# Whole-row qkv weights on a second DMA queue, and the first two groups projected chunk by chunk

**Profile.** One profiled execution on the slowest core, in us unless ns is written; L12 is line 12 of the kernel. 1 busy time (PEld: TensorE's weight loads), 2 busy tenths in 40 slices (PEclk: granted clock), 3 DMA queues, 4 the chain that ended last, 5 costly groups with the idle time before them and its releaser, 6 DMA issues.

```text
span 91.2 us, 1739 instructions; the slowest of 8 cores (89.4 to 91.2 us)
## 1 busy us (share of the span) xinstructions
PE 78.1 (86%) x600; PEld 59.5 (65%) x600; DVE 66.2 (73%) x117; ACT 54.0 (59%) x129; POOL 52.8 (58%) x88
## 2 busy tenths in 40 slices
PE   4976249999999999797799999999999999999700
PEld 1212035585688467585688799888898898887500
DVE  1234095699999999999989999429394367857770
ACT  5111565989969869943562675748520965795140
POOL 4230269689599829447826237696804218699650
PEclk9999975999999999999999999999999999999999
DMA  1969898100878910000000000000000000003306
GB/s 34 215 185 209 268 380 283 37 0 0 139 77 144 149 18 4 0 4 7 0 0 0 0 0 7 0 0 0 0 0 7 0 0 0 0 0 122 115 14 216
DMA packets 5736, 6.01 MB, mean 66 GB/s; under 512 B 352, under 2 KB 5216, under 8 KB 5728
## 3 DMA queue, kind: packets, MB, share of 16 engines
q1 hardware_dynamic: 4400, 4.72, 17.8%
q0 software_dynamic: 1328, 1.18, 9.6%
HBM read 6.03 MB, written 1.05 MB: 78 GB/s over the span
## 4 chain that ended last, share of the span: by engine, by line
PE 48%; POOL 11%; DVE 10%; issue 9%; DMA 9%; ACT 6%; SPq 3%; POOLq 1%; DVEq 0%; ACTq 0%
PE ps L441 9%; PE ps L438 9%; DMA xT_in<-x_t 9%; PE ps L455 7%; PE ps L334 4%; PE ps L375 3%; POOL h_l L1067 3%; POOL y_l L1058 3%; DVE cum_kv L784 2%; PE ps L276 2%; PE ps L277 2%; PE ps L370 2%; PE ps L369 2%; PE ps L280 2%; DVE rec L796 2%
## 5 line engine op out<-in xcount | busy, mean ns | idle before, releaser
L796 DVE RECIPROCAL rec<-cum_w 128x256 f32<-128x256 f32 x8 | 13.8, 1731 | 0.0
L1067 POOL TENSOR_TENSOR h_l<-h,h_h 128x512 f16<-128x512 f32 x8 | 9.6, 1215 | 4.6 <-ACT h_h L627 4.6
L856 DVE SCALAR_TENSOR_TENSOR h<-ps,sil_gate 128x512 f32<-128x512 f32 x12 | 8.2, 683 | 5.6 <-PE ps L441 5.6
L620 ACT ACTIVATE sil_gate<-ps 128x512 f32<-128x512 f32 x12 | 7.2, 596 | 7.0 <-PE ps L441 6.8
L441 PE MATMUL ps<-x1T_l,gate_w 128*128 128x256 f16 x48 | 9.2, 273 | 0.0
L441 PE MATMUL ps<-x1T_l,up_w 128*128 128x256 f16 x48 | 9.2, 273 | 0.0
L438 PE MATMUL ps<-x1T_h,up_w 128*128 128x256 f16 x48 | 9.2, 273 | 0.0
L438 PE MATMUL ps<-x1T_h,gate_w 128*128 128x256 f16 x48 | 9.2, 273 | 0.0
L369 PE MATMUL ps<-y_h,swi_hi 128*128 128x256 f16 x32 | 7.6, 273 | 0.6 <-ACT y_h L601 0.6
L455 PE MATMUL ps<-down_w,h_l 128*128 128x256 f16 x48 | 7.5, 273 | 0.3 <-POOL h_l L1067 0.3
L370 PE MATMUL ps<-y_h,swi_lo 128*128 128x256 f16 x32 | 7.6, 272 | 0.0
(11 more groups left out here) (113 smaller groups left out, 224.0 us busy)
## 6 DMA issues: line engine op xcount, KB each, us to landing
x_in<-x SPq DMA_DIRECT2D x4, 256.0 KB, 7.8
qkv_st<-w_qkv_t SPq DMA_DIRECT2D x3, 256.0 KB, 4.7
xT_in<-x_t SPq DMA_DIRECT2D x3, 256.0 KB, 8.6
out<-o_sb SPq DMA_DIRECT2D x3, 256.0 KB, 2.2
swi_st<-w_swiglu_t SPq DMA_DIRECT2D x1, 512.0 KB, 8.7
gate_w<-w_gate_t POOLq DMA_DIRECT2D x1, 384.0 KB, 5.3
up_w<-w_up_t POOLq DMA_DIRECT2D x1, 384.0 KB, 6.8
down_w<-w_down_t POOLq DMA_DIRECT2D x1, 384.0 KB, 5.4
```

Of the source, the lines that this page charges most:

```text
L620: nc.scalar.activation(sil_gate[:, g % 2, jp], halves(GU_BANKS[k][0]), ACT.Silu, scale=DEQ).then_inc(silgate_ready, 1)
L796: nc.vector.reciprocal(rec[:, g % 2, c, :], cum_w[:, g, c, :]).then_inc(rec_ready, 1)
L856: nc.vector.scalar_tensor_tensor(h[:, g % 2, jp], halves(GU_BANKS[k][1]), DEQ, sil_gate[:, g % 2, jp], ALU.mult, ALU.mult).then_inc(h_read ...
L1067: nc.gpsimd.tensor_sub(h_l[:, g % 2, 2 * jp:2 * jp + 2, :], h[:, g % 2, jp], h_h[:, g % 2, 2 * jp:2 * jp + 2, :]).then_inc(h_lo_pool, 1)
```

**Starting point.**

- time, median of 3 runs: 94.42 us (93.55 to 95.43)
- span of the profiled execution, slowest core: 91.2 us (cores 89.4 to 91.2)
- TensorE (PE) busy: 78.1 us, 86%
- VectorE (DVE) busy: 66.2 us, 73%
- ScalarE (ACT) busy: 54.0 us, 59%
- GpSimd (POOL) busy: 52.8 us, 58%
- DMA: 6.01 MB, mean 66 GB/s

**Reference program.**

```python
qkv = einsum('btd,ed->bte', rms_norm(x), w_qkv)
q, k, v = split(qkv, 3, axis=-1)
w = exp(rms_norm(k))
kv = cumsum(w * v, axis=1)
w = cumsum(w, axis=1)
y = sigmoid(rms_norm(q)) * kv / (w + 1e-06)
u, g = split(einsum('bte,fe->btf', y, w_swiglu), 2, axis=-1)
a = x + einsum('btd,ed->bte', u * silu(g), w_out)
x1 = layernorm(x + a)
h = silu(x1 @ wg.T) * (x1 @ wu.T)      # wg, wu, wd: integers / 127, hidden width 768
out = layernorm(x1 + h @ wd.T)
```

**Patch.** The qkv weights are loaded as whole rows of one chunk (q, k and v together, 384 KB) by two transfers that ScalarE issues as its first instructions, no longer as three parts on SyncE's queue. Transposed x comes as half of the tokens (groups 0 and 1) by chunk, and then the other half in one transfer, behind x of groups 0 and 1 and ahead of the swiglu weights. TensorE projects q and k of both groups over chunk 0 ahead of chunk 1, and v of both groups before the first transposes. The order of the transposes, two PSUM banks of the projections and that of tq are other ones, one more warm-up matmul runs, and the splits of x and v go by chunk; the low parts of x of groups 0 and 1 are all made by GpSimd, where VectorE made those of group 1. Nothing behind the third group's projections is reordered on TensorE.

```diff
-WARM_UP = 8
+WARM_UP = 9
+FIRST = SEQ // 2
-QK_BANKS = ((0, 1), (6, 7), (0, 1), (0, 1))
-V_BANKS = (2, 2, 2, 1)
-W_BANK, KV_BANK, TQ_BANK = 3, 4, 5
+QK_BANKS = ((0, 1), (6, 7), (1, 0), (0, 1))
+V_BANKS = (2, 5, 2, 1)
+W_BANK, KV_BANK = 3, 4
+TQ_BANKS = (0, 5, 5, 5)
...
         # SyncE
-            sp.dma_start(xT_in[:, 0, rows(0)], by_chunk(x_t)[:, 0, rows(0)]).then_inc(first_xT_loaded, 16)
-            load_qkv("qk0", slice(0, 1), QK)
-            sp.dma_start(xT_in[:, 1, rows(0)], by_chunk(x_t)[:, 1, rows(0)]).then_inc(xT_loaded[0], 16)
-            load_qkv("qk1", slice(1, 2), QK)
-            load_x(0)
-            load_qkv("v", slice(0, KC), V)
-            load_xT(1)
+            load_xT(0)          # xT_in[:, c, 0:FIRST]
+            load_xT(1)
+            load_x(0)
+            load_x(1)
+            load_xT_late()      # xT_in[:, :, FIRST:SEQ]
             sp.dma_start(swi_st[:, :, :], by_chunk(w_swiglu_t)).then_inc(w_in["swi"], 16)
-            load_xT(2)
-            load_x(1)
-            load_xT(3)
+            load_x(2)
             sp.dma_start(wo_st[:, :, :], by_chunk(w_out_t)).then_inc(w_in["wo"], 16)
-            load_x(2)
             load_x(3)
...
         # TensorE
+            def stage_a_qk_chunk(c, tiles):
+                pe.wait_ge(xT_hi, c + 1)
+                pe.wait_ge(qk_hi_done, c + 1)
+                for n in tiles:
+                    part(n)
+                pe.wait_ge(qk_lo_done, c + 1)
+                for n in tiles:
+                    part(n, low_w=True)
+                pe.wait_ge(xT_lo, TT * c + tiles[-1] // TT + 1)
+                for n in tiles:
+                    last = part(n, low_x=True)
+                    if c == KC - 1:
+                        last.then_inc(qk_filled, 1)
...
             warm_up()
-            stage_a_qk_first()
+            stage_a_qk_chunk(0, (0, 1))
+            stage_a_qk_chunk(0, (2, 3))
+            stage_a_qk_chunk(1, (0, 1))
             stage_a_v(0)
-            stage_a_qk(1, 0)
+            stage_a_qk_chunk(1, (2, 3))
+            stage_a_v(1)
             stage_t_w(0)
-            stage_a_qk(1, 1)
-            stage_t_kv(0)
-            stage_a_v(1)
             stage_t_q(0)
             stage_a_qk(2, 0)
+            stage_t_kv(0)
+            stage_t_w(1)
+            stage_t_kv(1)
+            stage_t_q(1)
             stage_a_qk(2, 1)
-            stage_t_w(1)
-            stage_t_q(1)
-            stage_t_kv(1)
             stage_a_v(2)
...
         # ScalarE
+            load_qkv(0)         # qkv_st[:, c, :] <- by_chunk(w_qkv_t)[:, c, :]
+            load_qkv(1)
             nc.scalar.preload_act_table(ACT.Exp)
-            first_xT_hi_part()
+            xT_hi_part(0)
+            v_hi_part(0)
+            xT_hi_part(1)
+            v_hi_part(1)
             x_squares(0)
-            v_hi_part()
             qk_squares(0, 0)
             qk_squares(0, 1)
             tanh_exp(0, 0)
             tanh_exp(0, 1)
-            xT_hi_part(2)
             x_squares(1)
             qk_squares(1, 0)
             qk_squares(1, 1)
+            xT_late_hi_part(2)
             x_squares(2)
-            x_squares(3)
             tanh_exp(1, 0)
             tanh_exp(1, 1)
+            x_squares(3)
...
         # VectorE
             qk_hi_part(0)
             qk_lo_part(0)
+            v_lo_part(0)
             qk_hi_part(1)
             qk_lo_part(1)
-            xT_hi_part(1)
-            v_lo_part()
-            xT_lo_part(1)
+            v_lo_part(1)
             swi_hi_part()
             swi_lo_part()
             kv_tiles(0)
...
         # GpSimd
-            first_xT_lo_part()
+            xT_lo_part(0, 0)
+            xT_lo_part(0, 1)
+            xT_lo_part(1, 0)
+            xT_lo_part(1, 1)
             rx_rows(0)
             rqk_tiles(0, 0, 1)
             rqk_tiles(0, 1, 2)
             rx_power(0)
-            xT_lo_part(2)
             rx_rows(1)
+            rqk_tiles(1, 0, TT)
             rx_power(1)
-            rqk_tiles(1, 0, TT)
+            xT_late_lo_part(2)
```

More of the change, by code:

```diff
@@ L161, in rows @@
             return slice(g * GT, (g + 1) * GT)
-        w_in = {n: sem(f"{n}_loaded") for n in ("qk0", "qk1", "v", "swi", "wo", "gate", "up", "down")}
-        first_xT_loaded = sem("first_xT_loaded")
-        xT_loaded = [sem(f"xT_loaded{g}") for g in range(NG)]
+        w_in = {n: sem(f"{n}_loaded") for n in ("qkv0", "qkv1", "swi", "wo", "gate", "up", "down")}
+        xT_loaded = [sem(f"xT_loaded{c}") for c in range(KC)]
+        xT_late_loaded = sem("xT_late_loaded")
         x_loaded = [sem(f"x_loaded{g}") for g in range(NG)]
@@ L176, in post_ln_layer_kernel @@
         xT_hi, xT_lo = sem("xT_hi"), sem("xT_lo")
-        first_xT_hi = sem("first_xT_hi")
+        xT_late_hi, xT_late_lo = sem("xT_late_hi"), sem("xT_late_lo")
         ssx_ready, argx_ready, rx_ready = sem("ssx_ready"), sem("argx_ready"), sem("rx_ready")
@@ L218, in _, with load_xT, load_xT_late @@
         def _(sp):
-            def load_xT(g):
-                sp.dma_start(xT_in[:, :, rows(g)], by_chunk(x_t)[:, :, rows(g)]).then_inc(xT_loaded[g], 16)
+            def load_xT(c):
+                sp.dma_start(xT_in[:, c, 0:FIRST], by_chunk(x_t)[:, c, 0:FIRST]).then_inc(xT_loaded[c], 16)
+            def load_xT_late():
+                sp.dma_start(xT_in[:, :, FIRST:SEQ], by_chunk(x_t)[:, :, FIRST:SEQ]).then_inc(xT_late_loaded, 16)
             def load_x(g):
@@ L224, in load_x @@
                 sp.dma_start(x_in[:, tiles, :], x_tiles[:, tiles, :]).then_inc(x_loaded[g], 16)
-            def load_qkv(name, c, cols):
-                sp.dma_start(qkv_st[:, c, cols], by_chunk(w_qkv_t)[:, c, cols]).then_inc(w_in[name], 16)
-            sp.dma_start(xT_in[:, 0, rows(0)], by_chunk(x_t)[:, 0, rows(0)]).then_inc(first_xT_loaded, 16)
-            load_qkv("qk0", slice(0, 1), QK)
-            sp.dma_start(xT_in[:, 1, rows(0)], by_chunk(x_t)[:, 1, rows(0)]).then_inc(xT_loaded[0], 16)
-            load_qkv("qk1", slice(1, 2), QK)
+            load_xT(0)
+            load_xT(1)
             load_x(0)
-            load_qkv("v", slice(0, KC), V)
-            load_xT(1)
+            load_x(1)
+            load_xT_late()
             sp.dma_start(swi_st[:, :, :], by_chunk(w_swiglu_t)).then_inc(w_in["swi"], 16)
-            load_xT(2)
-            load_x(1)
-            load_xT(3)
+            load_x(2)
             sp.dma_start(wo_st[:, :, :], by_chunk(w_out_t)).then_inc(w_in["wo"], 16)
-            load_x(2)
             load_x(3)
@@ L269, in stage_a_qk @@
                 dst = ps[:, QK_BANKS[g][t], :]
-                wait(pe, xT_hi, g + 1)
+                pe.wait_ge(xT_late_hi, g - 1)
                 if g == 2:
-                    pe.wait_ge(w_ready, t + 1)
-                elif g == 3:
-                    pe.wait_ge(w_ready, n - 1)
+                    if t == 0:
+                        pe.wait_ge(w_ready, TT)
+                    else:
+                        pe.wait_ge(num_ready, 1)
+                else:
+                    pe.wait_ge(w_ready, (TT + 1 - t) + TT * (g - 1) - 1)
                 for c in range(KC):
@@ L277, in stage_a_qk @@
                     mm(dst, xT_h[:, c, cols], qkv_lo[:, c, QK], start=False, stop=False)
-                wait(pe, xT_lo, g + 1)
+                pe.wait_ge(xT_late_lo, g - 1)
                 for c in range(KC):
@@ L281, in stage_a_qk, with part @@
                 last.then_inc(qk_filled, 1)
-            def stage_a_qk_first():
-                def part(t, c, low_x=False, low_w=False):
-                    return mm(ps[:, QK_BANKS[0][t], :], (xT_l if low_x else xT_h)[:, c, t * P:(t + 1) * P],
+            def stage_a_qk_chunk(c, tiles):
+                def part(n, low_x=False, low_w=False):
+                    return mm(ps[:, QK_BANKS[n // TT][n % TT], :], (xT_l if low_x else xT_h)[:, c, n * P:(n + 1) * P],
                               (qkv_lo if low_w else qkv_hi)[:, c, QK], start=(c == 0 and not low_x and not low_w),
@@ L288, in part @@
                               stop=(c == KC - 1 and low_x))
[L290 to L307, removed]
-            def stage_a_v(g):
-                wait(pe, xT_hi, g + 1)
-                wait(pe, xT_lo, g + 1)
-                if g == 0:
[L314 to L318, removed]
+                pe.wait_ge(xT_hi, c + 1)
@@ new lines, in stage_a_qk_chunk @@
+                pe.wait_ge(qk_hi_done, c + 1)
[9 more added lines that the diff above has]
+                        last.then_inc(qk_filled, 1)
+            def stage_a_v(g):
+                if g < TT:
+                    pe.wait_ge(xT_lo, TT * (KC - 1) + g + 1)
+                else:
+                    pe.wait_ge(xT_late_hi, g - 1)
+                    pe.wait_ge(xT_late_lo, g - 1)
+                if g == 0:
+                    pe.wait_ge(v_hi_done, KC)
+                    pe.wait_ge(v_lo_done, KC)
+                if g == 2:
+                    pe.wait_ge(kv_ready, TT)
+                elif g == NG - 1:
@@ L340, in stage_t_q @@
```

(43 more changed lines are left out.)

**Effect.** Change in run time: +9.8%.

The changed kernel takes 103.26 us (median of 4 runs, 102.61 to 104.68) against 93.98 us for the kernel before on the same chip: a ratio of 1.098, 95% interval 1.091 to 1.105. It is 9.3 us slower. The prediction was 93.2 us, range 91.6 to 94.8.

A forecast was written before the change was run, and what follows sets the result against it. The prediction took VectorE's gapless chain as the bound: first kv product from 16.3 to 15.4 us, plus 0.3 us of gap saved ahead of the scan, makes 1.2 us; 94.4 - 1.2 = 93.2 us, range 91.6 to 94.8 us.

The forecast's parts named there:

- carried unshrunk through gapless VectorE to the end: From the first kv product on: the 1.2 us saved ahead reaches the end whole, 94.4 to 93.2 us.
- TensorE's lead would be lost in waits for VectorE: Behind the head: TensorE's lead of 2.9 us and more is lost waiting for VectorE's scans, reciprocals and y.
- both chunks of weights in at about 8 us: In the head: whole weight rows on a queue of their own bring both chunks in at about 8 us.
- squares from 10.3 us: In the head: ScalarE's squares of q and k begin at 10.3 us, 1 us earlier than before.
- The prediction's own start, 16.29 us: Start of VectorE's first kv product in the kernel before, from which the prediction counted its saving.
- its forecast of 15.4 us: Start of the first kv product after the change: near 15.2 us, perhaps held until 15.5 us by the swiglu split.
- the risk: In the head: queues share transfer engines, chunks and swiglu weights land later, TensorE's clock falls again; 95.2 us in all.
- only 0.10 went to slower: Chance that the whole kernel is slower by over 2%, beside 0.57 within 2% and 0.33 faster by over 2%.

**Why the prediction was wrong.**

The prediction was 1.2 us faster; the kernel is 9.3 us slower (103.3 against 94.0 us).

**The main cause is the new order of TensorE's work behind the head, which the prediction did not price.** The projection of the third group's first tile stands ahead of the transposes of kv of group 0 and waits for the late half of x, whose high and low parts ScalarE and GpSimd now make later; and the projection of its second tile (tile 5 of tiles 0 to 7) stands behind all transposes of group 1, because its PSUM bank (the one in which the transposed tanh of q of group 0 now stands) and its place in the program were taken. With the transposes of kv of group 0 moved back ahead of the one projection and the other moved ahead of all transposes of group 1, and the new loads and chunked projections kept, the kernel took 96.3 us against 93.7 us before: 6.7 of 9.3 us returned. With the late place of tile 5 alone given to the kernel before, that kernel went from 93.7 to 96.9 us.

**The step that failed** is "carried unshrunk through gapless VectorE to the end". The prediction put at nothing what the change does to TensorE's order behind the head. It took VectorE's chain for the limit because VectorE was busy 8.00 of 8.00 us, and therefore took a start saved for an end saved. But VectorE was gapless only because each tile arrived just in time through TensorE, ScalarE and GpSimd. From the first kv product to p of group 0 it took 16.15 us before and 22.7 us after (medians of the cores), with waits on the slowest core of 3.85 us for transposes of kv and 3.16 us for rx, and a y product of 1.91 us instead of 0.68 us. Nor was VectorE gapless to the end: between 60 and 80 us of the kernel before it was busy 12.85 us, and TensorE all 20. The sentence that TensorE's lead would be lost in waits for VectorE held only on the surface: TensorE did wait 3.54 us for VectorE's kv product of group 1, but that product was late because VectorE had waited 3.85 us for TensorE.

**How the delay spread.** All engines run in order. A late tile 5 held ScalarE's squares of it (34.27 us, 23.55 us before); behind them stood the high part of y of group 0 (35.51 us, 25.18 before), and on GpSimd the norms, the low part of y and rx. GpSimd was idle for 9.4 us in one piece. A single projection, which took about 1.3 us in the kernel before, held up three other engines from its late place: ScalarE for 8.9 us, GpSimd for 9.4 and VectorE for 3.16 us.

**The head started VectorE's chain later, not earlier.** The prediction had both chunks of weights in at about 8 us and squares from 10.3 us. The split of the second chunk started at 9.5 us in the median of the cores (6.95 before) and the squares at 12.4 us (10.1 before). The kv product started at 17.1 us against 15.1 us. That is most of the rest of the loss: with the orders mended, 2.6 us stayed, and the start was 2.5 us late. These starts are good to about 1 us, as the kernel before started that product at 16.05 us in another execution, with only work behind the head moved. The prediction's own start, 16.29 us, was that of the slowest core, the latest of eight: against the median of 15.1 us its forecast of 15.4 us was no gain. The prediction knew the risk and named it, with the swiglu weights at 14.5 us and the kv product at 16.6 us or later; they were split from 15.1 us in the median (14.45 us on the slowest core), and on six of eight cores the kv product started directly behind that split. It gave 95.2 us for that case, which is near the 96.3 us of the kernel with the orders mended. But only 0.10 went to slower.

Why the weights are late is in part argued. Tiles 0 and 1 used to need 256 KB of x and 512 KB of weights; now they need 512 KB and 768 KB. Transfers moved faster, 280 and not 191 GB/s between 4 and 8 us on the slowest core, which is 1.5 times (116 and 129 GB/s in the 4 us ahead of that), where the bytes ahead grew from 768 to 1280 KB, 1.7 times. By the Trainium skill, page "DMA: Bandwidth & Descriptors", section "Issuing engines are not separate DMA queues", transfers issued by different engines end up on the same 16 DMA engines and interleave. One run fits this and does not show it: with the swiglu weights loaded earlier, on the other queue, the split of the second chunk started at 10.6 us in the median, and at 9.4 to 10.2 us in five executions with them in their place. That the bytes alone account for the late start was not isolated. Loading the swiglu weights earlier and finishing group 0 first, together, brought nothing (97.0 us): the first kv product then waited 2.3 to 2.8 us for rx on every core, so the swiglu weights alone do not hold the start.

**The clock** fell to 0.50, 1.2 GHz, from about 20 to 33 us on the slowest core, after TensorE had been busy 1.84 of 4 us. With zeros multiplied in those waits it stayed at full level and the kernel took 101.45 us, 8.0 us over the kernel before instead of 9.3. So it is a follower, worth about 1.3 us.

**What was right:** that TensorE would get ahead in the head and that this lead would not shorten the time. Between 12 and 16 us it was busy 4.00 us at clock 1.00, where it had been busy 3.35 us at 0.57, and between 16 and 20 us it was busy only 1.84 us.

**What to carry to other kernels.**

When a change moves early work forward, list what it moves back on each in-order engine, and for each piece ask who stands behind it; a bank that an early tile now occupies is paid by a later tile that must wait for it. "Engine X is gapless" is a statement about the arrival of its inputs, not a licence to leave the feeding order unpriced. Put work whose inputs come late behind work that is ready, and before coarser transfers, count the bytes that must land before the first useful product can finish.

**What the runs showed of the hardware beyond the expected.**

VectorE's y product, two SBUF inputs of 128x512, took 0.68 us in the kernel before and 1.91 us in the changed one, where GpSimd subtracted x and then the output weights beside it (39.63 to 40.78 and 40.74 to 41.88 us). It ended 0.56 us behind GpSimd's second one. Where tile 5's projection was moved ahead and GpSimd was not in such a subtraction as it started, it took 0.68 us again, on all eight cores. The Trainium skill, page "SBUF — State Buffer", section "SBUF: two separate sides", says that VectorE with two SBUF inputs and GpSimd reading SBUF take one port pair as an exclusive lock; the traces agree, with 1.2 us of delay on every core of the four kernels in which tile 5 was late, and the delay reached beyond the first of the two subtractions. The head of the changed kernel fits it: the low part of the second chunk's weights (128x512), begun while GpSimd subtracted x, took 1.04 us, and that of the first chunk, begun 0.11 us ahead of GpSimd, 0.69 us as in the kernel before.

Thirty-five products of zeros, put where TensorE had to wait anyway, took the changed kernel from 9.3 to 8.0 us over the kernel before: on the slowest core the halved clock outlasted the waits (the last ended at 29.70 us, the clock was 0.5 to about 33 us), and tile 5's projection, which VectorE's chain needed, ran in it.
